# A graph and slice-attention kernel: the messages of a tile of nodes begun eight chunks into the next period instead of one period later

### Which function is being tuned?

```python
h = layernorm(x)
msg = einsum('nd,rde->rne', h, weight)[edge_type, src]      # 8 relations, 256x256 each
m = segment_sum(msg, dst)
x = x + h @ sl_w.T + sl_b + m / max(deg, 1)
y = layernorm(x)
sw = softmax(((y @ W_x + b_x) per head @ W_slice + b_slice) / temp)   # (node, head, slice)
token = sum_n(fx * sw) / (sum_n(sw) + 1e-5)                  # fx = y @ W_fx + b_fx, per head
o = attention over the 64 tokens of each head (W_q, W_k, W_v)
x = x + (sum over slices of o * sw) @ W_out + b_out
```

### Which lines change?

`BACK` falls from 2 to 1 and the four parts of `messages` stand at chunks 8, 10, 12 and 13 of the period next to the tile's own, where they stood at 1, 4, 7 and 11 of the period after that. They wait until seven chunks (`SLACK`) of that period are added, and the preparation stage tests the edge list against this new bound. All other steps of a tile come one chunk later within the period and one period sooner. Three tiles are left for the lists written by hand, not four. For the last two, the softmax subtracts the least on VectorE, takes one exponential over 512 columns, and sums on VectorE.

```diff
-BACK = 2
+BACK = 1
+SLACK = 7
-            for n, ahead in enumerate((3, 0)):
+            for n, ahead in enumerate((CPT - SLACK, 0)):
-    S_HT, S_HTC, S_OWN, S_OWNADD = 10 - CPT, 11 - CPT, 13 - CPT, 14 - CPT
-    S_DEG, S_XS, S_STATS, S_AGGR, S_STD, S_XN = 14, 15, 16, 17, 18, 22
-    S_XT, S_XTC, S_LG, S_ADD, S_MIN, S_EXP = 23, 24, 26, 28, 29, 30
-    S_INV, S_REAL, S_SW, S_SUM, S_TOK, S_SWT, S_SWTC, S_OUT = 35, 36, 37, 39, 43, 47, 48, 50
-    STEPS = 3 * CPT
-    MSG = (1, 4, 7, 11)
+    S_HT, S_HTC, S_OWN, S_OWNADD = 11 - CPT, 12 - CPT, 14 - CPT, 15 - CPT
+    S_DEG, S_XS, S_STATS, S_AGGR, S_STD, S_XN = 15, 16, 17, 18, 19, 23
+    S_XT, S_XTC, S_LG, S_ADD, S_MIN, S_EXP = 24, 25, 27, 29, 30, 31
+    S_INV, S_REAL, S_SW, S_SUM, S_TOK, S_SWT, S_SWTC, S_OUT = 36, 37, 38, 40, 44, 48, 49, 51
+    STEPS = 4 * CPT
+    S_LESS, S_TOTAL = STEPS, STEPS + 1
+    MSG = (8, 10, 12, 13)
...
+        if n == S_LESS:
+            from_lg, from_least, _, _ = softmax_in(t, general)
+            dve.wait_ge(least_ok, t + 1)
+            nc.vector.tensor_tensor(heads(from_lg), heads(from_lg), per_head(from_least), ALU.subtract).then_inc(less_ok, 1)
+        if n == S_TOTAL:
+            _, _, to_ex, to_tot = softmax_in(t, general)
+            dve.wait_ge(ex_ok, t + 1)
+            nc.vector.reduce_sum(to_tot, heads(to_ex), AX_X).then_inc(total_ok, 1)
...
+        if ends(t, general) and t >= TILES - 2:
+            act.wait_ge(less_ok, t + 1 - (TILES - 2))
+            nc.scalar.activation(to_ex, from_lg, ACT.Exp, scale=-1.0).then_inc(ex_ok, 1)
+            return
...
-                        done = CPT * (t + BACK) - 3
+                        done = CPT * (t + BACK) + SLACK
...
-                a, b, c, d = range(TILES - 4, TILES)
-                messages(*divmod(c, TPT), 0)
...
+                b, c, d = range(TILES - 3, TILES)
                 messages(*divmod(d, TPT), 0)
                 messages(*divmod(d, TPT), 1)
+                steps(c, S_XT)
                 messages(*divmod(d, TPT), 2)
-                steps(c, S_XT)
+                steps(c, S_LG)
                 messages(*divmod(d, TPT), 3)
-                steps(c, S_LG)
-                steps(a, S_TOK)
-                steps(d, S_XT)
-                steps(b, S_TOK)
-                steps(d, S_LG)
-                steps(b, S_SWT)
+                steps(b, S_TOK, S_SWT)
+                steps(d, S_XT, S_LG)
                 steps(c, S_TOK, S_SWT)
                 steps(d, S_TOK, S_SWT)
```

More of the change, by code:

```diff
@@ L634, in main_pass @@
     least_ok = sem("s_least_ok")
+    less_ok = sem("s_less_ok")
+    total_ok = sem("s_total_ok")
     ex_ok = sem("s_ex_ok")
@@ L663, in ends @@
     def ends(t, general):
-        return not general and isinstance(t, int) and t >= TILES - 4
+        return not general and isinstance(t, int) and t >= TILES - 3
     def turned(t, general):
@@ L739, in tile_dve @@
             nc.vector.tensor_reduce(to_least, heads(from_lg), AX_X, ALU.min).then_inc(least_ok, 1)
+        if n == S_LESS:
[6 more added lines that the diff above has]
+            nc.vector.reduce_sum(to_tot, heads(to_ex), AX_X).then_inc(total_ok, 1)
+            dve.wait_ge(total_ok, t + 1 - (TILES - 2))
         if n == S_INV:
@@ L836, in tile_pe @@
                     if ends(t, general):
-                        pe.wait_ge(swT_ok, min(t - 1, TILES - 4))
+                        pe.wait_ge(swT_ok, min(t - 1, TILES - 3))
                     else:
@@ L869, in beside @@
         found = []
-        for back in range(BACK - 1, BACK + 3):
+        for back in range(BACK - 1, BACK + 4):
             turn, at = (i, k - back) if k >= back else (i - 1, k - back + TPT)
@@ L1073, in period @@
                     for turn, at, off in beside(i, k):
-                        if off == 2 * CPT:
+                        if off == 3 * CPT:
                             store_slices(sp, turn, at)
@@ L1145, in period @@
                             tile_act(act, turn, at, off + c)
-                        if c == S_XS + 1:
+                        if c == (S_XS + 1) % CPT:
                             for turn, at, off in work:
-                                if off == 0 and not (isinstance(turn, int) and turn == TURNS - 1):
+                                if off + c == S_XS + 1 and not (isinstance(turn, int) and turn == TURNS - 1):
                                     clear(turn, at)
@@ L1157, in _ @@
                 several(act, TURNS, turn, 2)
-                a, b, c, d = range(TILES - 4, TILES)
-                deviation(act, b)
-                copy_xT(act, b)
-                copy_hT(act, d)
+                b, c, d = range(TILES - 3, TILES)
                 deviation(act, c)
-                copy_swT(act, *divmod(a, TPT))
-                exponentials(act, b)
                 copy_xT(act, c)
+                exponentials(act, c)
+                copy_swT(act, *divmod(b, TPT))
                 deviation(act, d)
                 copy_xT(act, d)
-                exponentials(act, c)
-                copy_swT(act, *divmod(b, TPT))
+                copy_swT(act, *divmod(c, TPT))
                 exponentials(act, d)
-                copy_swT(act, *divmod(c, TPT))
                 copy_swT(act, *divmod(d, TPT))
@@ L1241, in steps @@
                         tile_dve(dve, t // TPT, t % TPT, n)
[L1243 to L1251, removed]
+                b, c, d = range(TILES - 3, TILES)
+                steps(c, S_STATS, S_AGGR, S_XN)
                 steps(b, S_INV, S_SW, S_SUM)
+                steps(c, S_ADD, S_MIN, S_LESS)
                 steps(d, S_DEG, S_XS, S_STATS, S_AGGR)
-                steps(c, S_ADD)
+                steps(c, S_TOTAL, S_INV)
                 steps(d, S_XN)
[L1256 to L1259, removed]
+                steps(c, S_SW, S_SUM)
+                steps(d, S_ADD, S_MIN, S_LESS, S_TOTAL, S_INV, S_REAL, S_SW, S_SUM)
             with dve.Else():
```

### What did one profiled run look like?

The page is one execution under the profiler, slowest core; times in us unless marked ns, Lnnn a source line. Parts: engine busy times, 40 slices in busy tenths (PEclk is TensorE's granted clock), DMA queues, the critical chain, the costliest instruction groups (busy, mean ns, idle before and its releaser), DMA issues. The chain is left out here.

```text
span 2521.5 us, 50237 instructions
## 1 busy us (share of the span) xinstructions
PE 2269.5 (90%) x13186; PEld 1955.2 (78%) x13186; DVE 1335.6 (53%) x3689; ACT 696.2 (28%) x2400; POOL 1683.5 (67%) x1797
## 2 busy tenths in 40 slices
PE   1368999998999999999999999999999999997999
PEld 0257888887878888888888878888888888884788
DVE  5635555555555555555555555555555555553222
ACT  5512222323323323232332333332222233221000
POOL 0067777777777777777777777777777777750730
PEclk9999999999999999999999999999999999997899
DMA  8843444444444444444444444444444444444982
GB/s 253 250 125 109 129 136 136 137 135 136 136 135 136 132 128 137 138 135 138 135 137 136 137 138 135 137 132 137 130 137 137 136 137 136 135 111 164 346 278 76
DMA packets 169181, 372.17 MB, mean 148 GB/s; under 512 B 38099, under 2 KB 86364, under 8 KB 168862
## 3 DMA queue, kind: packets, MB, share of 16 engines
q0 software_dynamic: 79968, 218.47, 30.7%
q1 hardware_dynamic: 74781, 137.09, 16.5%
q10 hardware_dynamic: 14112, 12.85, 1.5%
HBM read 304.04 MB, written 64.23 MB: 146 GB/s over the span
## 5 line engine op out<-in xcount | busy, mean ns | idle before, releaser
L1113 POOL DMA_INDIRECT a_rows<-table,a_idx x1666 | 1609.8, 966 | 511.3 <-issue 355.1
L1286 PE MATMUL ap_chunk<-a_spot,a_rows 128*128 128x96 f32 x6664 | 933.1, 279 | 138.0 <-DVE acc L1209 66.9
L1286 PEld LDWEIGHTS ap_chunk<-a_spot,a_rows 128*128 128x128 f32 x6664 | 880.6, 195 | 214.5 <-DVE acc L1209 84.1
L1209 DVE TENSOR_TENSOR acc<-acc,ap_chunk 128x192 f32 x1666 | 586.0, 352 | 772.9 <-PE ap_chunk L1286 706.3
L1301 PE MATMUL ap_acc<-w_sb,acc 128*128 128x257 f32 x3136 | 770.9, 389 | 0.0
L1301 PEld LDWEIGHTS ap_acc<-w_sb,acc 128*128 128x128 f32 x3136 | 575.7, 194 | 69.1
L785 ACT ACTIVATE s_ex<-s_lg,s_least 128x64 f32<-128x64 f32 x776 | 258.7, 334 | 155.7 <-DVE s_least L739 155.7
L776 ACT ACTIVATE s_hT<-sp_x 128x256 f32<-128x256 f32 x98 | 37.6, 383 | 711.4 <-PE sp_x L817 711.4
L1189 DVE TENSOR_TENSOR a_spot<-a_count,keys 128x384 f32<-128x384 f32 (+1 forms) x392 | 225.6, 576 | 1.0 <-issue 1.0
L848 PEld LDWEIGHTS sp_tok<-s_xn,s_sw 128*128 128x128 f32 x784 | 149.5, 191 | 64.2 <-issue 45.4
L848 PE MATMUL sp_tok<-s_xn,s_sw 128*128 128x256 f32 x784 | 186.7, 381 | 2.9 <-DVE s_sw L754 2.9
(11 more groups left out here) (161 smaller groups left out, 1234.9 us busy)
## 6 DMA issues: line engine op xcount, KB each, us to landing
mid<-s_sx SPq DMA_DIRECT2D x98, 384.0 KB, 3.1
o_sl<-mid SPq DMA_DIRECT2D x98, 384.0 KB, 5.9
a_rows<-table,a_idx POOLq DMA_INDIRECT x1666, 2.8
p_x<-in_x SPq DMA_DIRECT2D x14, 896.0 KB
table<-p_hn SPq DMA_DIRECT2D x14, 896.0 KB, 8.2
s_bs<-in_x SPq DMA_DIRECT2D x98, 128.0 KB
s_hrow<-table SPq DMA_DIRECT2D x98, 128.0 KB
out<-o_ot ACTq DMA_DIRECT2D x98, 128.0 KB, 3.9
```

Of the source, the lines that this page charges most:

```text
L1113: pool.indirect_dma_start(out=rows[:, c, :], out_offset=None, in_=table, in_offset=bass.IndirectOffsetOnAxis(ap=idx[:, k, c:c + 1], axis=0 ...
L1209: nc.vector.tensor_tensor(a, a, p_chunk[:, c % BANKS, 0:KW].rearrange("p (a l) -> p a l", l=LOC), ALU.add).then_inc(added, 1)
L1286: e = nc.tensor.matmul(p_chunk[:, c % BANKS, h * KEYS:(h + 1) * KEYS], rows[:, c, h * P:(h + 1) * P], spot[:, c, :], start=True, stop=True)
```

### What were the times without the change?

| what | value |
|---|---|
| median of three executions | 2521.1 us (2519.36 to 2521.89) |
| the profiled execution, its own time | 2523.99 us |
| its span | 2521.5 us |
| granted TensorE clock, mean over the span | 0.982 |
| TensorE matmuls busy | 2269.5 us, 90% |
| GpSimd busy | 1683.5 us, 67% |
| VectorE busy | 1335.6 us, 53% |
| ScalarE busy | 696.2 us, 28% |
| first and last add of a chunk into `acc` | start at 144.3 and 2261.5 us |

### Faster or slower?

Change in run time: +10.8%.

The changed kernel takes 2794.46 us (median of 4, 2791.29 to 2797.53) against 2521.49 us (median of 4): 1.1078 times the time before, 95% interval 1.1063 to 1.1093. It is 273 us slower, and 44 us above the upper end of the predicted range.

A forecast was written before the change was run, and what follows sets the result against it. TensorE and GpSimd were taken to share the main loop's pace. 2521 us plus 155 (1.6 x 97 periods), minus 13 at the end, plus some 15 for jitter gave 2680 us, range 2590 to 2750.

The forecast's parts named there:

- Who paces the loop: Main loop: TensorE busy 20.1 of 20.96 us, GpSimd's gathers 21.6 us for 17, TensorE slack about 1.5 us per period.
- The dense stretch: Chunk 15 to the messages: VectorE's adds and steps need 7.5 us; TensorE takes 8.9 us, 3.7 of them stalls.
- A plain period: One main loop period: 8.9 us to the messages plus 14.3 us for the rest, 23.2 us against 21.6.
- The sum: Whole kernel: 2521 us, plus 155 for 97 longer periods, minus 13 at the end, plus some 15 for jitter: 2680.
- some 15 for jitter: Whole kernel: an allowance of some 15 us for jitter, added to the longer periods and the shorter tail.
- The end: Last chunk to token copy, 39 us: one tile's messages (7.7 us) leave and the last softmax shortens, 13 us off.
- The strongest way to the other side: Main loop: VectorE keeps up, stalls stay under 1.5 us, GpSimd sets the pace, only the tail counts: 2508 us; faster 0.10.

### Why the direction was right and the size was not

The main cause of the slowdown is the order of work on TensorE. The message products, the logits, the token products, the own-feature products and the transposes were spread over the period; in the changed kernel they stand together at chunks 8 to 14. For the ten chunks from 15 of one period to 7 of the next (the dense stretch) TensorE has only short chunk products, which cannot run more than three PSUM banks ahead of VectorE's adds, and VectorE has the layer norm, the softmax weights and two one-hot builds among those adds. With the message parts alone moved to chunks 8, 10, 12 and 13 in the kernel before, it took 2846.7 us against 2522.2. In the changed kernel (2794.5 us), 1.9 us of token products per period moved into that stretch took 161.7 us off, and two VectorE steps of 0.69 us moved out of it 85.2 us.

- **Who paces the loop.** The prediction had GpSimd and TensorE share the pace, with about 1.5 us of slack per period on TensorE. This held: GpSimd's idle time that ends with a chunk product grew from 152 us, in gaps of 0.3 us that it has without one too, to 408 us once TensorE's stalls passed that slack.
- **The dense stretch.** It put 7.5 us between the adds of chunks 15 and 6, and 8.9 us from chunk 15 to the messages. The trace has 7.57 and 8.7. It named the right engine and the right waits.
- **A plain period.** It gave 23.2 us, of which 14.3 lie from the messages to the next chunk 15. Plain periods took 23.1 to 23.4 at full clock, and 14.7 of one were that part. The first part was 0.2 us too long and the second 0.4 too short, so the close fit of the whole is in part luck. (Its own terms, 17.5 us less six chunks of 0.45 and a transpose of about 0.25, make 14.5, not 14.3.)
- **The sum.** Here the prediction failed. It set this plain period against the average of before, 21.6 us, took the difference times 97, 155 us, and covered all else with "some 15 for jitter". But an average holds the long periods too, at the turns' ends, and the plain period of before was 20.96 us. Plain against plain would have been 2.24 us, or 217 in 97 periods. The loop grew by 281, so the term put at 15 should have been about 126 us. It had two parts: the lower clock, and the periods that are not plain.

Mean length of a period in us, in the 70 periods from the first pause of VectorE on (a turn is seven periods, one pass of the engines' loops; VectorE issues nothing for about 4 us at the end of most turns, and in the period behind it folds the ring `acc`):

| period | before | changed | changed, five more products per period in TensorE's stalls |
|---|---|---|---|
| a turn's end, with the pause (10) | 24.1 | 29.0 | 28.0 |
| the one behind it, with the fold (10) | 20.9 | 26.4 | 24.8 |
| all others (50) | 21.3 | 23.8 | 23.3 |

- **The clock, at least 58 us.** Periods with the same stalls of about 3.5 us (a stretch of 8.7 us with 5.2 of work) kept the clock or lost some of it: of the 50, 18 were below full clock, most at 0.93 and 24.5 to 24.9 us, where the others have 23.3 at 1.00. What decides which of them does was not traced. With five extra products per period in the stalls the kernel took 2735.9 us and the granted clock of the span was 0.983 instead of 0.941. By the table about half of the gain lies in the 50 and half at the turns' ends and behind them. The Trainium skill, in "TensorE: Matmul & The Clock Gate", section "Part 1: The HAM clock gate", says that the default state is throttled and that activity releases it, with 1.2 and 2.4 GHz as its two states. The traces agree on the two states: during and behind the stall of 3.21 us at a turn's end the granted clock was 0.50 (1160.4 to 1170.5 us) and a message part begun in it took 3.08 us; the next, at full clock again, took 1.93.
- **The periods that are not plain, about 68 us, by difference.** With the extra products, which bring the clock back, the loop still took 223 us more than before, and 223 - 155 = 68. By the table, and beyond the 1.6 us that the sum had for every period, the turns' ends cost about 24 us (4.0 us each, less the 1.6), the periods behind them 23, and the 50 others 20, as between the turns the kernel before took 21.3 and not 21.6. At a turn's end VectorE issues nothing for about 4 us. Before, the products of one message part ran in that pause (the period took 23.7 us); in the changed kernel it falls into the dense stretch, with VectorE already behind. With VectorE's loop body written for two turns, six of ten such pauses went and 34.9 us with them, 5.8 each, some of it the lower clock behind the pause. The period behind kept its length in that run (25.6 to 26.7 us): there VectorE's fold of the ring, two instructions of 0.57 us in all and a wait of 0.46 behind them, now stands in the dense stretch, where in the kernel before it cost nothing (20.9 us). That the fold is the cause there was not tried by itself. The Trainium skill, in "Runtime: NRT & Kernel Launch", section "Instruction fetch mechanics", says that a taken branch to a target outside the part held on chip must fetch it first. That the pause went where the branch was removed fits this, and in each of the ten pauses of either kernel the DMA records have transfers of both instruction queues, one of 16 KB and one or two of 8 KB (from 1157.2 to 1161.3 us of the changed kernel: `q8 instruction: 1, 0.02, 1.6%` and `q14 instruction: 2, 0.02, 1.6%`). They stand at a turn's end without a pause too (one of each in 1140.6 to 1146.6 us of that run), and no row shows which engine they are for, so the cause of the pause stays open.
- **The end.** It took 13 us off for the tail. The stretch from the last add to the token copy went from 38.6 to 26.1 us, 12.5 less. How much of it is the three-tile order and how much the wide exponential was not tried apart.

The strongest way to the other side, VectorE keeping up through the bunch, did not happen: a plain period has four waits of TensorE for VectorE of 0.19 to 0.64 us in the stretch, beside shorter gaps, and about 3.5 us of it are not work.

The rival that it is the earlier start that costs fell with the run that bunches without starting earlier. That run took 52 us more than the changed kernel. It has the old end, 12.5 us longer. Of its 50 periods away from the turns' ends 31 were below full clock, against 18, while its plain ones took 23.4 us against 23.3, so most of the rest goes with the clock.

### What carries over to other kernels?

When two engines exchange small pieces through a few buffers, lay the long pieces of the one beside the long pieces of the other: shares of busy time do not change when they are bunched, but stalls appear as soon as the buffers are used up. When you price a new order by one plain period, price the exceptional periods too (loop ends, wraps, periods behind a stall), and do not compare a plain period with an average. Work moved away from a pause, or from an extra step once in a turn, may have been what hid it.

### What did the runs show of the hardware?

- TensorE's granted clock fell not only behind a single long wait. In 18 of 50 periods in which ten chunk products were stretched over 8.7 us, by waits of 0.2 to 0.6 us and shorter gaps, it was at half for a while as the stretch ended; most of these averaged 0.93 and took 24.5 to 24.9 us instead of 23.3. Five useless products per period, put into those waits (about 0.48 us each, as a message part of four takes 1.93), brought the clock of the span to 0.983 and took 58.5 us off the kernel.
- VectorE stood still for 3.9 us on average (4.4 at most) at ten ends of a loop body of seven periods, and with a body of 14 periods the idle time in such pauses fell from 39.0 to 17.9 us.
- At each of ten turns' ends of the changed kernel TensorE has a wait of 1.25 to 1.92 us ahead of VectorE's pause, and one of 1.80 us where VectorE has no pause. What it waits for was not traced.
